# Layer 0's slots in three levels of 8, 12 and 12 tiles, six blocks combined and four scaled and partly normalised among the slots, and chains of small operations run in turn

### What does this kernel compute?

```python
x = x + linear_attention(_ln_c(x), w_qkv, w_out, b_out)       # softmax of k over the tokens, 8 heads
t = _to_tokens(x)
t = t + moe_0(_ln_t(t), Wr, W1, W2)                           # softmax, top 2, gelu(t @ W1[e]) @ W2[e]
x = _from_tokens(t, x)
# whitening of y = _ln_c(x), in groups of 32 channels:
#   f = y - mean(y); cov = (1 - EPS) * f @ f.T / (N - 1) + EPS * eye; tr = trace(cov); sig = cov / tr
#   three times: P = (3.0 * P - P @ P @ P @ sig) / 2.0;  out = (P / sqrt(tr)) @ f * gamma + beta
x = x + whitening(_ln_c(x), gamma, beta)
t = _to_tokens(x)
t = t + moe_1(t, Wg, W1, W2)                                  # top 2, softmax of the two, silu
```

### What was edited?

- Layer 0 has three levels, of 8, 12 and 12 tiles; layer 1 keeps four of 8. The last level of both has four classes of rows (those counted up to tile 16, 24, 28 and 32), and blocks 0 to 3, 4 and 5, and 6 have results complete after slots known beforehand; block 6's results are loaded apart from block 7's.
- Blocks 0 to 6 are combined by the generator that runs among the slots, what is left of it right behind them; it starts at slot 51 in layer 0 and 58 in layer 1, one piece a slot. In layer 0 the scaling of blocks 0 to 3 runs among the slots too, and ScalarE normalises them from slot 66 on. Only block 0 gives the centre.
- A dependent operation of VectorE is now a `link` of a chain, and `together` issues the links of several chains in turn. The last route's ranks and gates come after slot 1, and the schedules of level 1 and later run among the slots.
- The reciprocal root has one cubic and one Newton step (8 operations) instead of three Newton steps (11). Scatters wait by block instead of by half level. The bias of layer 1 is added after the covariance is complete.

```diff
-LEVELS = 4
-LEVEL_TILES = TILES // LEVELS
-LEVEL_BLOCKS = LEVEL_TILES // BLK
+LEVEL_TILES = ((8, 12, 12), (8, 8, 8, 8))
+CLASS_ENDS = (((8,), (16, 20), (16, 24, 28, 32)), ((8,), (16,), (16, 24), (16, 24, 28, 32)))
...
-LEVEL_ENDS = tuple(TOPK * LEVEL_TILES * (j + 1) - (E - 1) for j in range(LEVELS - 1)) + (TOPK * TILES + E - 1,)
-CLASSES = (1, 1, 2, 3)
+LEVEL_ENDS = tuple(tuple(TOPK * t - (E - 1) for t in ends[:-1]) + (TOPK * TILES + E - 1,) for ends in LEVEL_TILE_ENDS)
+RESULTS = tuple((((0, 4), LEVEL_STARTS[l][-1] + E), ((4, 6), TOPK * 24 + E - 1), ((6, 7), TOPK * 28 + E - 1))
+                for l in range(LAYERS))
...
-COMBINE = ((0, 4), (4, 6), (6, 8))
-CENTRE_BLOCKS = 3
-COMBINE_AT = 63
-LATE_NORM_AT = 5
+CENTRE_BLOCKS = 1
+COMBINE_AT = (51, 58)
+EARLY_NORM_AT = 66
+STEPS_PER_SLOT = 5
+EARLY_STORES = 4
+LATE_NORM_AT = 2
 WARM_BEFORE_SLOTS = (0, 12)
-GIVE_BACK_AMONG = ((12, 13, 14, 15), tuple(range(16)))
+GIVE_BACK_AMONG = (((), (), tuple(range(9, 24))), ((), (), (12, 13, 14, 15), tuple(range(16))))
...
-         ("whiten",): [Norm(0, 6, dve=2, act=2), Norm(6, 8, dve=2, act=2)],
+         ("whiten",): [Norm(0, 4, act=BLK), Norm(4, 8, dve=2, act=2)],
...
+            def dispatch(l, j, give_back):
                 issued = 0
                 for k in range(TOPK):
+                    for b in level_blocks(l, j):
+                        rows = slice(b * BLK, (b + 1) * BLK)
                         if k:
+                            pool.wait_ge(dispatched[l, b], 16 * BLK)
                             aims.inc(nc.gpsimd.tensor_copy(xn[:, rows, GATE], gate1[:, rows]))
+                            aims.inc(nc.gpsimd.iota(xn[:].bitcast(I32)[:, rows, AIM:AIM + 1], [[TOPK, BLK], [0, 1]],
+                                                    base=b * BLK * TOPK + k, channel_multiplier=TILES * TOPK))
                             aims.wait(pool)
                         else:
+                            pool.wait_ge(slots_ready, route_of(l, b * BLK) + 1)
+                            pool.wait_ge(gates_ready, route_of(l, b * BLK) + 1)
+                            wait_normed(pool, ("route", l), b)
+                        for t in range(b * BLK, (b + 1) * BLK):
                             nc.gpsimd.indirect_dma_start(slot_x[l], bass.IndirectOffsetOnAxis(ap=slot[:, k, t:t + 1], axis=0),
+                                                         xn[:, t, :], None).then_inc(dispatched[l, b], 16)
+                            if issued in GIVE_BACK_AMONG[l][j]:
                                 give_back()
                             issued += 1
...
+                    for blocks, done in RESULTS[l]:
+                        if s == done + RING:
+                            wait_returned(sp, l, done - 1)
+                            load_results(l, range(*blocks))
                     load_slot(l, s)
+                for blocks, done in RESULTS[l]:
+                    if done + RING >= SLOTS:
+                        wait_returned(sp, l, done - 1)
...
+                    if late and s >= EARLY_NORM_AT:
+                        next(late, None)
...
-            slots(0, last_route(0))
             early, late = NORMS["whiten",]
-            run(share_norm(early, early.blocks))
+            early_norms = share_norm(early, early.blocks, one_by_one=True)
+            slots(0, last_route(0), early_norms)
+            run(early_norms)
...
+            def link(instruction, steps=1):
+                step.inc(instruction)
+                done = step.n
+                for _ in range(steps):
+                    yield
+                dve.wait_ge(dve_step, done)
+            def together(*chains):
+                chains = list(chains)
+                while chains:
+                    for chain in tuple(chains):
+                        if next(chain, chain) is chain:
+                            chains.remove(chain)
+                    yield
+            def run(pieces):
+                for _ in pieces:
+                    pass
+            def by_steps(chain):
+                while next(chain, chain) is not chain:
+                    for _ in range(STEPS_PER_SLOT - 1):
+                        next(chain, None)
+                    yield
+            def rsqrt(y, v, v_cubic, v_half, t, q, ready=None):
+                yield from link(nc.vector.tensor_scalar(y.bitcast(I32), v.bitcast(I32), -0.5, RSQRT_GUESS, ALU.mult, ALU.add))
+                yield from link(nc.vector.tensor_tensor(t, y, y, ALU.mult))
+                yield from link(nc.vector.tensor_tensor(t, t, v_cubic, ALU.mult))
+                yield from link(nc.vector.scalar_tensor_tensor(q, t, -10.0 / 3.0, t, ALU.add, ALU.mult))
+                yield from link(nc.vector.scalar_tensor_tensor(y, q, 5.0, y, ALU.add, ALU.mult))
+                yield from link(nc.vector.tensor_tensor(t, y, y, ALU.mult))
+                yield from link(nc.vector.tensor_tensor(t, t, v_half, ALU.mult))
+                last = nc.vector.scalar_tensor_tensor(y, t, 1.5, y, ALU.add, ALU.mult)
+                if ready is None:
+                    yield from link(last)
+                else:
+                    last.then_inc(ready, 1)
...
-            def last_route(l):
+            def last_route_begins(l, *others):
                 r = len(ROUTE_TILES[l]) - 1
                 first, n = route_tiles(l, r)
-                if l:
-                    second_logits(r)
-                run(pick_experts(l, r))
                 for b in range(BLOCKS - 1 if l == 0 else first // BLK, BLOCKS):
                     tile_stats(slice(BLK * b, BLK * (b + 1)))
-                find_scale(slice(first, first + n), LN_T_EPS)
+                run(together(pick_experts(l, r), find_scale(slice(first, first + n), LN_T_EPS), *others))
                 find_gaps(l, r)
-                find_slots(l, r)
-                find_gates(l, r)
+            def last_route_ends(l):
+                r = len(ROUTE_TILES[l]) - 1
+                run(together(find_slots(l, r), find_gates(l, r)))
...
-                last_route(l)
-                levels, combining = itertools.chain(schedule(l, 2), schedule(l, 3)), combine_blocks(l, range(0, COMBINE[1][1]))
+                levels = itertools.chain(*(schedule(l, j) for j in range(1, LEVELS[l])))
+                first, second = combine_blocks(l, range(0, 4)), combine_blocks(l, range(4, BLOCKS - 1))
+                scaling = () if l else by_steps(find_spread(NORMS["whiten",][0]))
+                combining = itertools.chain(first, scaling, second)
+                last_route_begins(l)
                 dve.wait_ge(experts_loaded[l], 32)
                 for s in range(SLOTS):
                     n = l * SLOTS + s
                     o = n % 2
-                    if s in LEVEL_STARTS:
-                        dve.wait_ge(scheduled, l * LEVELS + LEVEL_STARTS.index(s) + 1)
+                    if s in LEVEL_STARTS[l]:
+                        wait_scheduled(dve, l, LEVEL_STARTS[l].index(s))
                     dve.wait_ge(xg_turn_done, n + 1)
                     nc.vector.tensor_copy(xg_t[:, o, :], bank[o][:, 0:P]).then_inc(xg_t_ready, 1)
                     nc.vector.tensor_copy(w1_tile[:, o, :], w1_sb[:, e, :]).then_inc(w1_tile_ready, 1)
-                    next(levels, None)
-                    if s >= COMBINE_AT:
+                    if s == 1:
+                        last_route_ends(l)
+                    elif s > 1:
+                        for _ in range(STEPS_PER_SLOT):
+                            next(levels, None)
+                    if s >= COMBINE_AT[l]:
                         next(combining, None)
-                        next(combining, None)
-                run(combining)
-            def run(pieces):
-                for _ in pieces:
-                    pass
+                return combining
...
+                root = rsqrt(rstrace[:], trace[:], trace_t[1][:], trace_t[0][:], trace_t[2][:], trace_t[3][:])
                 for it in range(1, WH_ITERS):
                     dve.wait_ge(whiten_ready, 2 * it)
                     nc.vector.tensor_scalar(pm15[:], pm[:], 1.5, None, ALU.mult)
+                    run(itertools.islice(root, 3))
                     dve.wait_ge(whiten_done, 2 * it)
                     nc.vector.tensor_copy(pq[:], bank[5][:, 0:2 * C]).then_inc(whiten_ready, 1)
+                    run(itertools.islice(root, 2))
...
             dve.wait_ge(update_added, GB)
-            run(pick_experts(0, 0))
             tile_stats(slice(BLK * (GB - 1), BLK * GB))
-            find_scale(slice(0, GT), LN_T_EPS, counts=2)
+            run(together(pick_experts(0, 0), find_scale(slice(0, GT), LN_T_EPS, counts=2)))
             find_gaps(0, 0)
-            find_slots(0, 0)
-            find_gates(0, 0)
-            max_k(1)
+            max_k_early(1, 12 * CG)
+            run(together(find_slots(0, 0), find_gates(0, 0)))
+            max_k(1, 12 * CG)
             add_bias_logit(1)
```

(160 more changed lines are left out.)

188 lines of the change are left out of this document (81 added, 107 removed).

### What does the profiler show before the change?

One profiled execution on the slowest core, in us unless ns is written; L12 is line 12 of the kernel. 1 busy time (PEld: TensorE's weight loads), 2 busy tenths in 40 slices (PEclk: granted clock), 3 DMA queues, 4 the chain that ended last, 5 costly groups with the idle time before them and its releaser, 6 DMA issues.

```text
span 504.2 us, 11542 instructions
## 1 busy us (share of the span) xinstructions
PE 410.9 (81%) x3104; PEld 380.2 (75%) x3104; DVE 294.6 (58%) x1073; ACT 229.9 (46%) x501; POOL 307.3 (61%) x358
## 2 busy tenths in 40 slices
PE   5988687168999999999667577735989999999990
PEld 2676376167999999999537467734879999999990
DVE  5965976977433333338898468897753333333652
ACT  2864656164455455454344412204635554554540
POOL 6321476777777777764462004777777777777550
PEclk9999989669999999999969678666999999999996
DMA  7910011323233233373094000132423323446525
GB/s 236 339 38 0 2 43 50 95 69 88 74 103 92 80 97 107 107 239 124 33 307 110 1 1 26 48 92 59 107 70 99 96 80 86 110 105 221 195 79 177
DMA packets 40939, 51.47 MB, mean 102 GB/s; under 512 B 7888, under 2 KB 28752, under 8 KB 40752
## 3 DMA queue, kind: packets, MB, share of 16 engines
q1 hardware_dynamic: 32240, 32.90, 23.5%
q0 software_dynamic: 8640, 17.84, 10.4%
HBM read 28.79 MB, written 21.92 MB: 101 GB/s over the span
## 4 chain that ended last, share of the span: by engine, by line
PE 54%; DVE 35%; issue 5%; DMA 2%; DVEq 1%; ACT 1%; POOL 0%; SPq 0%; POOLq 0%
PE psum L976 23%; PE psum L990 22%; DVE stats L1106 5%; PE psum L963 3%; DVE xn L1141 2%; DVE x_sb L1211 2%; DVEq L1419 1%; PE psum L916 1%; DVE w_tile L1422 1%; DVE ln_t L1097 1%; DVE ln_t L1098 1%; DVE rstd L1099 1%; DMA qkv<-result 1%; DVE qkv L1398 1%; DVE x_sb L1401 1%
## 5 line engine op out<-in xcount | busy, mean ns | idle before, releaser
L605 POOL DMA_INDIRECT result<-qkv x142 | 139.5, 982 | 59.8 <-ACT qkv L751 32.2
L976 PE MATMUL psum<-xg_t,w_tile 128*128 128x128 f32 x1136 | 155.2, 281 | 19.8 <-DVE xg_t L1421 18.4
L594 POOL DMA_INDIRECT slot_x<-xn,slot x128 | 127.0, 993 | 67.7 <-issue 33.4
L976 PEld LDWEIGHTS psum<-xg_t,w_tile 128*128 128x128 f32 x1136 | 141.4, 196 | 24.0 <-DVE xg_t L1421 22.5
L990 PE MATMUL psum<-w_sb,h_t 128*128 x1136 | 152.5, 278 | 0.2
L990 PEld LDWEIGHTS psum<-w_sb,h_t 128*128 128x128 f32 x1136 | 139.2, 193 | 1.4 <-issue 0.6
L745 ACT ACTIVATE h_t<-psum 128x512 f32<-128x512 f32 x142 | 84.8, 597 | 98.7 <-PE psum L976 96.1
L1421 DVE COPY xg_t<-psum 128x128 f32<-128x128 f32 x142 | 41.3, 291 | 148.5 <-PE psum L963 131.2
L751 ACT ACTIVATE qkv<-psum,qkv 128x128 f32<-128x128 f32 x142 | 52.3, 368 | 46.2 <-PE psum L990 45.3
L1422 DVE COPY w_tile<-w_sb 128x512 f32 x142 | 62.8, 442 | 0.4 <-issue 0.4
L656 ACT ACTIVATE xn<-x_sb,shift,rstd 128x128 f32<-128x128 f32 x72 | 29.7, 482 | 35.3 <-DVE shift L1129 35.3
(11 more groups left out here) (224 smaller groups left out, 459.8 us busy)
## 6 DMA issues: line engine op xcount, KB each, us to landing
qkv<-slot_x SPq DMA_DIRECT2D x142, 65.0 KB, 1.9
qkv<-result SPq DMA_DIRECT2D x16, 512.0 KB, 5.1
w_sb<-in_L_ffn_W SPq DMA_DIRECT2D x2, 2048.0 KB, 11.2
result<-qkv POOLq DMA_INDIRECT x142, 2.4
slot_x<-xn,slot POOLq DMA_INDIRECT x128, 2.4
out<-x_sb SPq DMA_DIRECT2D x8, 256.0 KB
slot_x<-empty SPq DMA_DIRECT2D x16, 65.0 KB, 2.1
x_sb<-in_x SPq DMA_DIRECT2D x1, 1024.0 KB, 8.0
```

Of the source, the lines that this page charges most:

```text
L594: nc.gpsimd.indirect_dma_start(slot_x[l], bass.IndirectOffsetOnAxis(ap=slot[:, k, t:t + 1], axis=0), xn[:, t, :], None).then_inc(dispatche ...
L605: nc.gpsimd.indirect_dma_start(result[l], bass.IndirectOffsetOnAxis(ap=xg.bitcast(I32)[:, n % RING, AIM:AIM + 1], axis=0), y[:, n % RING, ...
L976: last = nc.tensor.matmul(bank[2 + o][:, t * P:(t + 1) * P], w1_tile[:, o, t * P:(t + 1) * P], xg_t[:, o, :], start=True, stop=True)
```

### How long did it take before?

| | us |
|---|---|
| median of the runs | 506.4 |
| the profiled execution, its own time | 505.92 |
| its span | 504.2 |
| TensorE busy | 410.9 |
| GpSimd busy | 307.3 |
| VectorE busy | 294.6 |
| ScalarE busy | 229.9 |
| L976, up products of the slots, 1136 | 155.2 |
| L990, down products of the slots, 1136 | 152.5 |
| L594, scatters, 128 | 127.0 |
| L605, give-backs, 142 | 139.5 |

### Did it help?

Run time went up by 0.6%.

The changed kernel takes 510.6 us (median of four runs, 508.86 to 511.07) against 506.9 us for the kernel before beside it (four runs): ratio 1.006, 95% interval 1.0036 to 1.0083. It is slower by 0.6%, where 487 us had been forecast. The profiled execution of the changed kernel is the fastest of its four, 508.86 us; the other three took 510.4 to 511.1.

What follows compares the result with a forecast made beforehand. Bounds: TensorE feeding slots, GpSimd scattering rows, VectorE's small dependent operations between the loops. Terms 4.5 - 10 - 2 - 15 + 3 - 1.5 = -21 gave 485.4 us, called 487 as chains may interleave less well; range 478 to 497.

Steps and rivals of the forecast that it cites:

- Slot 9 of layer 0 at 124 us: Layer 0's slot loop: third block's first scatter at 98 us, level's last at 120, slot 9 at 124; earlier start eaten.
- Slot 33 near 175 us: Layer 0's slot loop: scatters and give-backs end near 171, then 38 slots at 1.9 us end it at 249, +4.5.
- The covariance products: Between the loops: product sum ends 25 us after layer 0's loop instead of 35, as scaling and normalising leave the path, -10.
- Whitening, -2 us: Between the loops: the whitening chain loses two operations and most of its root, -2 us.
- Routes of layer 1, -15 us: Layer 1, first logits to first slot, 48.8 us before: interleaving hides scaling; schedules, last ranks and gates leave, -15 us.
- Layer 1's loop, +3 us: Layer 1's slot loop carries the VectorE work moved out of the routes, +3 us.
- The tail, -1.5 us: Behind layer 1's last slot: one block instead of two shortens the 5.37 us load, -1.5 us.
- The named way to slower, 510 us: Layer 0 starves at slots 9 and 33 for 15 us more; VectorE's queue stretches both loops as much; slower: chance 0.05.

### Why was the prediction wrong?

The forecast was 487 us, within 478 to 497; the changed kernel took 510.6.

The main cause of the slower time is a place in SyncE's queue. The eight fills of the lists' ends are issued before level number 2; with three levels in layer 0 that is the last level, and the ring of 20 buffers lets SyncE get there only at 170.2 us, when GpSimd's scatters are done too: a buffer is free when its slot's results are given back, and these give-backs stand among the scatters. The fills take 8.1 us, slot 33's load waits for them, and TensorE stands 9.5 us. With the fills alone moved one level forward the kernel took 500.75 us instead of 510.6, faster than before the change (0.988): this alone is enough to turn the sign. It does not explain the whole miss, as 500.75 still lies above the forecast's range: the other steps below add to it. With GpSimd's additions released and layer 1's fills moved too, three levels still took 498.2. With layer 0 back in four levels, where the fills stand before the third level again, the kernel took 496.2 us.

Step by step:

- **Slot 9 of layer 0 at 124 us: right.** Its rows were turned at 126, after a 13 us wait. The third block's first scatter came at 98.9 (forecast 98), the level's last at 120.0 (120). That the loop's earlier start, 95.9 instead of 104.2 us, would be eaten was right too. With the other faults mended (fills of both layers before the second level, GpSimd's additions not held back), going back to four levels was worth 4.7 us more (498.2 to 493.45).
- **Slot 33 near 175 us: the step that failed.** It came at 182.6, and the loop ended at 260.1 instead of 249. The scatters were as forecast, the last issued at 169.9 and over at 171, and with the fills moved slot 33 came at 174.6. The forecast followed only GpSimd's scatters to the start of the last level and left out what SyncE has to issue there. The rest of the miss is the stretch behind it: 38 slots at 1.9 us are 72 us, the forecast reckoned with 74, and they took 77.5; the first of them alone took 3.6 us, as TensorE came out of the wait at its low clock.
- **A baseline misread.** 244.5 us was taken as the end of layer 0's loop before. It was VectorE's copy of the last slot's rows; the last down product ended at 248.6. The covariance products thus ended 31.0 us after the loop, not 35. After the change it was 24.3 (forecast 25), a gain of 6.7 and not 10.
- **Whitening, -2 us: wrong sign, +3.7.** The shorter root was counted, but not that the change moves GpSimd's eight bias additions from beside the normalising to beside the whitening. VectorE's operations on 128x128 tiles there took up to 1.30 us instead of 0.29. Without GpSimd's wait for the covariance this stage took 10.7 us (12.2 before the change), so the shorter chain itself was worth 1.5, and the kernel took 506.8 us, 3.8 less. The Trainium skill, page "SBUF — State Buffer", section "SBUF: two separate sides", calls the port pair that GpSimd and VectorE share an exclusive lock, held for a whole instruction. The trace agrees in size: an addition takes 1.26 us, and two of the blocked operations 1.23 and 1.25. Not every operation there was blocked: one product of two tiles in SBUF took its usual 0.29 us among them.
- **Routes of layer 1, -15 us: -10.1.** The interleaving works: picking experts and scaling the last 16 tiles together took 5.6 us (335.1 to 340.7). But after the second part's ranks VectorE waited 4.4 us for TensorE, which runs 24 filler products (48 in the trace, which records each as two) between the ranks and the next update. The chain of waits of the changed kernel shows it:

```profile
321.91 0.43 PE psum L958 x2
...
322.57 7.04 PE psum L966 x48
329.61 1.00 PE psum L933 x8
330.92 0.60 DVE x_sb L1257
```

  Before the change VectorE was the slower of the two there, so the fillers cost nothing. What removing them would bring was not tried.
- **Layer 1's loop, +3 us: +5.9.** Here the mechanism was wrong, not only the size: the forecast priced VectorE's added work among the slots. The loop's last down product starts some 181 us after GpSimd's first scatter of the layer: 182.4 before the change, 181.2 after, 181.6 with the fills of layer 0 moved, 180.9 with four levels in layer 0, 181.3 when the fills of layer 1 were moved too, although that took a 7 us wait away, and 181.0 with those fills moved and three levels in layer 0. The slots' earlier start relative to that scatter (32.8 instead of 39.9 us) became waits for rows, in the changed kernel one of 6.15 us at slot 25. Starting them 3.6 us later by idle work left the kernel at 509.4 us. So of the gain in the routes hardly more than what moves the first scatter counts.

  The starts show where the two paths meet. In the changed kernel and the six variants of it GpSimd issues give-back 20, which frees the buffer for slot 40, 111.5 to 113.3 us after the first scatter, and slot 40's up products start at 119.8 to 121.2; from there TensorE goes at its own pace of 1.9 us a slot. Before the change TensorE never waited for rows and reached slot 40 at 122.9, so an earlier start could gain only 2 to 3 us. That GpSimd's chain is the bound is read from these starts; no run changed its pace. (In two runs the loop ended 185 us after the first scatter; there TensorE also lost 3 us before slot 59, as VectorE waited for results.)
- **The tail, -1.5 us: right**, -1.4.

The forecast was -21 us and the spans differ by +2.9. Of the 24 us between them, 10.4 arose up to the end of the covariance products (layer 0's loop ended 11.1 us later than forecast, 0.7 came back), 5.7 in the whitening, 5 in the routes and 3 in layer 1's loop. The named way to slower, 510 us, had two halves. Layer 0 starving at slots 9 and 33 is what happened; it was given too small a chance, because the second wait was sized from scatters alone. The other half, VectorE's longer queue stretching both loops as much again, did not: before its up products TensorE waited 3.7 us in all for VectorE, and 18.4 before the change, most of it at the first slots of the loops. That the measured 510.6 is so near to 510 is therefore in part luck.

### What carries over to other kernels?

When a stage boundary is moved, list everything that every queue issues at that boundary, the queue that only issues transfers too; 8 us of fills are free one level earlier. When one engine's fixed chain (here 64 scatters and the give-backs among them, at 1.27 us) bounds how far a loop can get, count from the first link of that chain, and value an earlier start of another engine only up to the slot where the two paths meet. When work moves off the path, look at what it will run beside.

### What did the runs show of the hardware?

- SyncE needs about 1.1 us for each transfer whose row comes from a register: eight fills took 8.0 to 9.2 us in all kernels. The issue of one is 0.34 us; of the rest the trace shows 0.27 us for reading the row and 0.15 us for register work behind it.
- The same VectorE operation took 0.29 us alone and 1.25 us beside back-to-back GpSimd additions. A copy from PSUM beside the same additions took its usual 0.29 us.
- TensorE came out of a wait for rows at the lower of its two clock levels, 1.2 instead of 2.4 GHz: the granted clock was 0.50 from 118 to 128 us, at the end of the 13 us wait at slot 9 and just behind it, and 1.00 from 130 on. After the 6 us wait at slot 25 of layer 1 the first eight up products took 1.71 us where eight take 0.89 in the steady loop. The first slot after each of the three waits took 3.2 to 3.6 us instead of 1.9, so the low clock cost 1.3 to 1.7 us each time. How much of the 3 to 5 us that the three levels cost is this clock and how much the wait was not separated.
